# A store with addition that waits for the ones in flight only at an expert's first tile

### Which function is being tuned?

```python
x = x + jnp.tanh(g_xattn[0]) * _L0_xattn_ref(_layernorm(x), ctx_2048)
x = x + jnp.tanh(g_ffn[0]) * _L0_ffn_ref(_layernorm(x), ...)
x = x + jnp.tanh(g_xattn[1]) * _L1_xattn_ref(_layernorm(x), ctx_2048, ...)
x = x + jnp.tanh(g_ffn[1]) * _L1_ffn_ref(_layernorm(x), ...)

def _L1_ffn_ref(x, gate_weight, ...):            # E, TOP_K = 8, 2
    routing_weights, selected = jax.lax.top_k(probs, TOP_K)
    routing_weights = routing_weights / routing_weights.sum(-1, keepdims=True)
    gup = jnp.einsum('th,eho->teo', xf, gate_up_proj) + ...lora...
    gates, h = jnp.split(gup, 2, axis=-1)
    h = jax.nn.silu(gates) * h
    out = jnp.einsum('tei,eih->teh', h, down_proj) + ...lora...
    out_sel = jnp.take_along_axis(out, selected[:, :, None], axis=1)
    y = jnp.einsum('tkh,tk->th', out_sel, routing_weights)
```

### What does the change do?

A table `meets`, made on the chip, says for each tile whether its store has to wait for the stores in flight: 16 where it must, 0 where not. It is 16 at an expert's first tile, and at its last tile where the filling rows name the tile's own tokens. GpSimd reads the number into a register and waits for `meets` plus the count that the buffer's earlier store has given in any case. The first four stores are waited for as before. The filling rows of a tile now name tokens that did not choose the expert, wherever at most 128 of the first 256 tokens chose it (before: only for experts with under 128 tokens); the tiles left over name rows apart from each other. For this a small product and a copy of its result (`near_count`) are added, and seven steps on VectorE. ScalarE looks up the first four row numbers before it waits for the scatters. The declarations are left out below.

```diff
@@ -1875,6 +1877,9 @@
         pe.matmul(bank[:, n:2 * n], self.before, self.both.rearrange("p t e -> p (t e)"), start=True, stop=False)
         pe.matmul(bank[:, n:2 * n], self.ones, self.earlier[:, 0:TT, :].rearrange("p t e -> p (t e)"),
                   start=False, stop=True).then_inc(self.ranked.sem, 1)
+        if b == 0:
+            pe.matmul(bank[:, 2 * n:2 * n + E], self.ones, self.earlier[:, 2, :], start=True,
+                      stop=True).then_inc(self.near_counted.sem, 1)
 
     def tensor_counts(self, pe, counts):
         pe.matmul(counts, self.ones, self.earlier[:, TT, :], start=True, stop=True).then_inc(self.ranked.sem, 1)
@@ -1951,8 +1957,9 @@
         dve.wait_ge(self.ranked.sem, self.ranked.at(b if b < B - 1 else B))
         if b == 0:
             dve.tensor_tensor(self.near, bank[:, n:n + 2 * E].rearrange("p (t e) -> p t e", t=2),
-                              self.token[:, 0:2].unsqueeze(2).to_broadcast([P, 2, E]),
-                              ALU.subtract).then_inc(steps.sem, 1)
+                              self.token[:, 0:2].unsqueeze(2).to_broadcast([P, 2, E]), ALU.subtract)
+            dve.wait_ge(self.near_counted.sem, self.near_counted.at(0))
+            dve.tensor_copy(self.near_count, bank[:, 2 * n:2 * n + E]).then_inc(steps.sem, 1)
             dve.wait_ge(steps.sem, step.next())
         dve.tensor_tensor(self.rank, bank[:, n:2 * n].rearrange("p (t e) -> p t e", t=TT),
                           self.first.unsqueeze(1).to_broadcast([P, TT, E]), ALU.add).then_inc(self.ranks_read.sem, 1)
@@ -2015,6 +2025,7 @@
         dve.wait_ge(self.numbered.sem, self.numbered.at(1))
         dve.tensor_copy(self.column[:, :], self.column_i[:, :])
         dve.tensor_copy(self.tile[:, :], self.tile_i[:, :])
+        dve.tensor_scalar(self.spare_rows[:, :], self.tile_i[:, :], float(-PAIRS // P), float(P), ALU.add, ALU.mult)
         dve.tensor_tensor(self.lower[:, :, :], r.number.unsqueeze(1).to_broadcast([P, E, E]),
                           r.number.unsqueeze(2).to_broadcast([P, E, E]), ALU.is_le)
 
@@ -2038,7 +2049,7 @@
         dve.tensor_tensor(self.past[:, :, :], self.upto[:, :].unsqueeze(1).to_broadcast([P, NT, E]),
                           self.tile[:, :].unsqueeze(2).to_broadcast([P, NT, E]), ALU.is_le).then_inc(sem, 1)
         dve.wait_ge(sem, step.next())
-        dve.tensor_reduce(self.expert[:, :], self.past[:, :, :], AX.X, ALU.add)
+        dve.tensor_reduce(self.raw[:, :], self.past[:, :, :], AX.X, ALU.add)
         dve.tensor_tensor(self.skipped[:, :, :], self.past[:, :, :],
                           self.tiles[:, :].unsqueeze(1).to_broadcast([P, NT, E]), ALU.mult).then_inc(sem, 1)
         dve.wait_ge(sem, step.next())
@@ -2048,10 +2059,10 @@
         dve.wait_ge(sem, step.next())
         dve.tensor_scalar(self.used[:, :], self.used[:, :], float(P), None, ALU.mult).then_inc(sem, 1)
         dve.wait_ge(sem, step.next())
-        dve.scalar_tensor_tensor(self.row_i[:, :], self.expert[:, :], float(REGION), self.used[:, :],
+        dve.scalar_tensor_tensor(self.row_i[:, :], self.raw[:, :], float(REGION), self.used[:, :],
                                  ALU.mult, ALU.add).then_inc(sem, 1)
         dve.wait_ge(sem, step.next())
-        dve.tensor_scalar(self.expert[:, :], self.expert[:, :], float(E - 1), None, ALU.min).then_inc(sem, 1)
+        dve.tensor_scalar(self.expert[:, :], self.raw[:, :], float(E - 1), None, ALU.min).then_inc(sem, 1)
         dve.wait_ge(sem, step.next())
         dve.tensor_scalar(self.high[:, 0, :], self.expert[:, :], 3.0, -3.0, ALU.is_ge, ALU.mult)
         dve.tensor_scalar(self.high[:, 1, :], self.expert[:, :], 6.0, -3.0, ALU.is_ge, ALU.mult).then_inc(sem, 1)
@@ -2089,13 +2100,13 @@
                                 start=t == 0, stop=t == 1)
         ins.then_inc(self.spares_found.sem, 1)
 
-    def vector_pads(self, dve, counts, bank):
+    def vector_pads(self, dve, bank):
 
 
         r, step, sem = self.router, self.step, self.steps.sem
         slot = r.token[:, 0:1]
         dve.wait_ge(self.spares_found.sem, self.spares_found.at(0))
-        dve.tensor_scalar(self.few[:, :], counts, float(P), None, ALU.is_lt).then_inc(sem, 1)
+        dve.tensor_scalar(self.few[:, :], r.near_count, float(P), None, ALU.is_le).then_inc(sem, 1)
         dve.wait_ge(sem, step.next())
         dve.scalar_tensor_tensor(self.few[:, :], bank[:, 0:E], slot, self.few[:, :], ALU.subtract,
                                  ALU.mult).then_inc(sem, 1)
@@ -2111,6 +2122,21 @@
         dve.wait_ge(sem, step.next())
         dve.tensor_scalar(self.pad[:, :], self.pad[:, :], self.spared[:, 0:1], None, ALU.add).then_inc(sem, 1)
         dve.wait_ge(sem, step.next())
+        dve.scalar_tensor_tensor(self.meets[:, :], self.raw[:, :], float(E), self.spare_rows[:, :], ALU.is_equal,
+                                 ALU.mult).then_inc(sem, 1)
+        dve.wait_ge(sem, step.next())
+        dve.tensor_tensor(self.pad[:, :], self.pad[:, :], self.meets[:, :], ALU.add).then_inc(sem, 1)
+        dve.wait_ge(sem, step.next())
+        dve.tensor_tensor(self.changed[:, 1:NT], self.raw[:, 1:NT], self.raw[:, 0:NT - 1], ALU.not_equal)
+        dve.tensor_scalar(self.changed[:, NT:NT + 1], self.raw[:, 0:1], 0.0, None, ALU.is_ge).then_inc(sem, 1)
+        dve.wait_ge(sem, step.next())
+        dve.scalar_tensor_tensor(self.meets[:, 1:NT], self.pad[:, 1:NT], slot, self.changed[:, 2:NT + 1],
+                                 ALU.is_equal, ALU.mult).then_inc(sem, 1)
+        dve.wait_ge(sem, step.next())
+        dve.tensor_tensor(self.meets[:, 1:NT], self.meets[:, 1:NT], self.changed[:, 1:NT], ALU.max).then_inc(sem, 1)
+        dve.wait_ge(sem, step.next())
+        dve.tensor_scalar(self.meets_i[:, 1:NT], self.meets[:, 1:NT], 16.0, None,
+                          ALU.mult).then_inc(self.meets_made.sem, 1)
 
 
 def stage_experts(K, rows, split, out):
@@ -2200,19 +2226,28 @@
                     route.pool_scatter(pool, b, n, rows)
             pool.wait_ge(route.kept.sem, route.kept.at(B - 1))
 
+            pool.wait_ge(plan.meets_made.sem, plan.meets_made.at(0))
+
             def add_rows(i):
 
+                if i >= YB:
+                    meets = pool.value_load(plan.meets_i[0:1, i:i + 1], min_val=0, max_val=16)
                 pool.wait_ge(index_made.sem, index_made.at(i))
                 pool.wait_ge(y_out.sem, y_out.at(i))
-                if i:
-                    wait_stored(pool, i - 1)
+                for j in range(max(i - YB + 1, 0), i):
+                    if j < YB:
+                        wait_stored(pool, j)
+                    else:
+                        pool.wait_ge(y_stored[j % YB].sem, meets + 16 * (j // YB))
+                        pool.sem_inc(K.apart, 1)
                 pool.indirect_dma_start(
                     out=out, out_offset=bass.IndirectOffsetOnAxis(ap=index[:, i:i + 1], axis=0),
                     in_=y[:, i % YB, :], in_offset=None, compute_op=ALU.add).then_inc(y_stored[i % YB].sem, 16)
 
             for i in range(NT):
                 add_rows(i)
-            wait_stored(pool, NT - 1)
+            for i in range(NT - YB, NT):
+                wait_stored(pool, i)
 
         @block.scalar
         def _(act):
@@ -2220,8 +2255,10 @@
                 route.scalar_norm(act, end, t)
             route.scalar_exp(act, end)
 
-            def load_x(i):
-                at = act.value_load(plan.row_i[0:1, i:i + 1], min_val=0, max_val=ROWS - P)
+            def look_up(i):
+                return act.value_load(plan.row_i[0:1, i:i + 1], min_val=0, max_val=ROWS - P)
+
+            def load_x(i, at):
                 if i >= XB:
                     act.wait_ge(x_turned.sem, x_turned.at(i - XB))
                     act.wait_ge(index_made.sem, index_made.at(i - XB))
@@ -2255,10 +2292,11 @@
                                scale=share[:, i:i + 1]).then_inc(y_out.sem, 1)
 
             act.wait_ge(plan.made.sem, plan.made.at(0))
+            found = [look_up(i) for i in range(AHEAD)]
             for n in range(2):
                 act.wait_ge(route.scattered[n].sem, route.scattered[n].at(B * TT - 1))
             for i in range(AHEAD):
-                load_x(i)
+                load_x(i, found[i])
             x_split(0)
             for i in range(NT):
                 if i + 1 < NT:
@@ -2268,7 +2306,7 @@
                     y_copy(i - 1)
                 h_split(i)
                 if i + AHEAD < NT:
-                    load_x(i + AHEAD)
+                    load_x(i + AHEAD, look_up(i + AHEAD))
             y_copy(NT - 1)
 
         @block.vector
```

More of the change, by code:

```diff
@@ L1722, in __init__ @@
         self.token_i, self.token, self.near = take(T, dt=I32), take(T), take(2, E)
+        self.near_count = take(E)
         assert table.used <= KT * HG * DH
@@ L1741, in __init__ @@
         self.ranked = Signal(K, "r_ranked")
+        self.near_counted = Signal(K, "r_near_counted")
         self.ranks_read = Signal(K, "r_ranks_read")
@@ L2000, in __init__ @@
```

(7 more changed lines are left out.)

### What does the profiler show before the change?

One profiled execution on the slowest core, in us unless ns is written; L12 is line 12 of the kernel. 1 busy time (PEld: TensorE's weight loads), 2 busy tenths in 40 slices (PEclk: granted clock), 3 DMA queues, 4 the chain that ended last, 5 costly groups with the idle time before them and its releaser, 6 DMA issues. The chain is left out here.

```text
span 1812.8 us, 27847 instructions
## 1 busy us (share of the span) xinstructions
PE 1585.2 (87%) x8466; PEld 1331.3 (73%) x8466; DVE 1164.6 (64%) x2609; ACT 772.7 (43%) x1629; POOL 541.0 (30%) x486
## 2 busy tenths in 40 slices
PE   5587666999995999999999999999999994897782
PEld 3465555787784888888888888888888874776661
DVE  7677837644425778777777877777777775442331
ACT  3443425344343545454545545454555540332221
POOL 2678531210101422333223332233211324122222
PEclk8788888999997999999999999999999996899896
DMA  3232142999995232231222312222000217667643
GB/s 139 117 139 107 55 157 82 181 177 178 180 178 119 78 99 79 85 112 63 94 80 88 110 65 96 88 93 77 16 11 24 106 71 278 210 161 210 149 81 42
DMA packets 154368, 202.72 MB, mean 112 GB/s; under 512 B 8993, under 2 KB 101537, under 8 KB 151985
## 3 DMA queue, kind: packets, MB, share of 16 engines
q1 hardware_dynamic: 140496, 172.74, 36.7%
q0 software_dynamic: 8176, 18.68, 5.5%
q10 hardware_dynamic: 5616, 10.31, 2.0%
HBM read 96.09 MB, written 105.61 MB: 111 GB/s over the span
## 5 line engine op out<-in xcount | busy, mean ns | idle before, releaser
L1372 ACT ACTIVATE prob<-p_s,a_bias,q_rs 128x512 f32<-128x512 f32 x256 | 199.0, 777 | 39.2 <-DVE a_bias L1445 38.9
L1380 ACT ACTIVATE pt_hi<-p_t 128x512 fp32r<-128x512 f32 x256 | 152.8, 597 | 72.2 <-PE p_t L1594 72.2
L1438 DVE TENSOR_REDUCE neg_max<-p_s 128x1 f32<-128x512 f32 x256 | 174.3, 681 | 3.1 <-PE p_s L112 2.7
L1459 DVE TENSOR_TENSOR pt_lo<-p_t,pt_hi 128x512 fp32r<-128x512 f32 x256 | 174.7, 682 | 0.3 <-ACT pt_hi L1380 0.3
L1276 POOL TENSOR_TENSOR q_rs<-q_ms,power 128x4 f32<-128x4 f32 x64 | 75.3, 1177 | 308.0 <-DVE q_ms L1433 308.0
L110 PE MATMUL p_o<-pt_hi,v_in 128*128 128x256 f32 x512 | 154.2, 301 | 1.2 <-issue 1.0
L1594 PE MATMUL p_t<-ident,prob 128*128 128x128 f32 x1024 | 153.9, 273 | 0.6 <-DVE prob L1454 0.5
L112 PE MATMUL p_o<-pt_hi,v_in 128*128 128x256 f32 x512 | 143.4, 280 | 0.0
L111 PE MATMUL p_o<-pt_lo,v_in 128*128 128x256 f32 x512 | 142.8, 279 | 0.0
L1594 PEld LDWEIGHTS p_t<-ident,prob 128*128 128x128 f32 x1024 | 122.6, 141 | 18.7 <-DVE prob L1454 1.9
L1428 DVE SCALAR_TENSOR_TENSOR q_lo<-p_q,qw,q_hi 128x512 fp32r<-128x512 f32 x64 | 48.1, 751 | 136.3 <-ACT q_sq L1366 136.3
(11 more groups left out here) (302 smaller groups left out, 4391.9 us busy)
## 6 DMA issues: line engine op xcount, KB each, us to landing
expert_rows<-f_zeros SPq DMA_DIRECT2D x16, 2322.0 KB, 34.5
e_w<-expert_weights SPq DMA_DIRECT2D x8, 3072.0 KB, 12.7
expert_weights<-m_hi SPq DMA_DIRECT2D x48, 256.0 KB, 2.1
expert_weights<-m_raw SPq DMA_DIRECT2D x48, 256.0 KB, 2.4
normed_rows<-expert_rows ACTq DMA_DIRECT2D x39, 258.0 KB, 2.8
keys_split<-k_out SPq DMA_DIRECT2D x4, 2048.0 KB, 6.4
values_split<-v_out SPq DMA_DIRECT2D x4, 2048.0 KB, 11.7
k_in<-keys_split SPq DMA_DIRECT2D x16, 512.0 KB, 4.9
```

The lines of the kernel that those rows point to most:

```text
L1372: act.activation(prob[:, u % 4, :], score_bank(it, u)[:, :], ACT.Exp, bias=bias[:, u:u + 1], scale=q_rs[:, u // TT % 2, u % TT:u % TT + 1] ...
L1380: act.activation(pt_hi[:, u // 2 % 2, :, (u % 2) * P:(u % 2 + 1) * P], p_t[u % 2][:, :].rearrange("p (t n) -> p t n", t=TT), ACT.Copy).the ...
L1438: dve.tensor_reduce(neg_max[:, u:u + 1], score_bank(it, u)[:, :], AX.X, ALU.max, negate=True).then_inc(max_made.sem, 1)
L1459: dve.tensor_tensor(pt_lo[:, u // 2 % 2, :, (u % 2) * P:(u % 2 + 1) * P], p_t[u % 2][:, :].rearrange("p (t n) -> p t n", t=TT), f32(pt_hi[ ...
```

### How long did it take before?

| what | before |
|---|---|
| time, median of 3 runs | 1813.18 us |
| time of the profiled execution | 1814.58 us |
| span of the profiled execution | 1812.8 us |
| PE busy | 1585.2 us (87%) |
| DVE busy | 1164.6 us (64%) |
| ACT busy | 772.7 us (43%) |
| POOL busy | 541.0 us (30%) |
| share of the span in the chain that ended last, DMA out<-e_y,e_index | 9% |
| first and last issue of a store with addition | 1552.8 us and 1803.1 us |

### What did the forecast say?

Waiting stores set the end; with the change TensorE sets the pace. 30.5 tiles at 5.2 us end at 1749, plus 2.6 and 9.7: 1761 us span, 1763 timed; with 2 us for a boundary store, 1766 us, range 1753 to 1786.

### Did it help?

New time over old: 0.9747, so faster.

| | before | with the change |
|---|---|---|
| time, median | 1810.11 us (4 runs, 1806.78 to 1815.32) | 1766.66 us (4 runs, 1758.66 to 1768.19) |
| ratio | | 0.9747, 95% interval 0.9712 to 0.9782 |
| span of the profiled execution | 1812.8 us | 1756.9 us |
| TensorE's first and last product on y | 1550.2 and 1783.6 us | 1549.4 and 1744.8 us |
| last store issued | 1803.1 us | 1747.2 us |

The kernel is 2.5% faster.

A forecast was written before the change was run, and what follows sets the result against it.

The forecast's parts named there:

- The stores set the end and held TensorE through the y buffers: Last stage before the change: one store every 6.6 us, last issued 19.5 us after TensorE's last product; TensorE waited 27.7 us.
- About eight stores still wait, 5 to 11 us each, and the four buffers take it up: Last stage: only the first few stores and about eight first tiles wait; the others go out behind 1.55 us of issue.
- Nothing moves before 1590 us: Start of the last stage: by 1590 TensorE had done 8.5 tiles, and that part stays as it was.
- 5.2 us a tile once TensorE sets the pace: TensorE in the last stage: 166 products, 24 to a tile, in 36 us at full clock; applied to the other 30.5 tiles.
- The last product at 1749 us, then 2.6 and 9.7 us: Kernel's end: last products at 1749 instead of 1783.6, 2.6 us to the store, 9.7 to the span's end: 1761 us.
- A register load and more waits per store, hidden: GpSimd's added work per store, hidden while a store takes under 5.2 us; six VectorE steps before tile 1, about 2 us.
- Look-ups before the scatters land give 1 us: Before the first tile loads: row numbers looked up before the scatters land give about 1 us back.
- The way to the other side: stores and tile loads slow each other in the DMA engines: Last stage: 39 stores land no faster than in single file, TensorE waits for x, end near 1825 us; chance of slower 0.02.

### Why was the prediction right, and where its steps were off?

The kernel became faster because the stores with addition no longer run in single file. In single file a store cost its issue, its landing and the start of the next, 5.4 to 6.7 us as a rule (7.5 once) and 10 to 12 us while expert weights were loading, 6.6 us on average, where TensorE needs 4.8 us for a tile. What shows it is the changed kernel with one constant changed so that every store waits: 0.9999 of the time before (0.9979 to 1.0020), while the change as it is gives 0.9747 and 0.9763 on two chips. Of the gain, 38.0 us in one profile and 31.2 in the other are a shorter stretch of products, and 17 us are the last store, which now follows the last product in 2.4 us instead of 19.5.

The forecast was 1766 us, between 1753 and 1786; measured were 1766.66 us, and 1765.88 on a second chip. The cause was the one forecast; that the total came so close is in part luck, as the pace of a tile was taken too long and the crowded tile loads were left out. Point by point, with two profiles of the changed kernel, of 1756.9 and 1765.3 us:

- **The stores set the end and held TensorE through the y buffers.** Right. TensorE's 27.7 us of waiting for the split of h came down to 1.4, and the last store from 19.5 us behind the last product to 2.4. With every store waiting both were back (26.0 and 19.3 us).
- **About eight stores still wait, 5 to 11 us each, and the four buffers take it up.** Right in what it did to TensorE, too dear in the single waits. Behind the fifth store, nine stores left later than the usual 1.2 us behind their copy on their own account: in the first profile four of them, among the weight loads, 8 to 11 us behind it and the other five only 1.6 to 1.9. ScalarE stood once, 3.6 us, for a buffer there, and not at all in the second. The margin is not wide: with every second store waiting the queue reached 23 us behind the copies and 10 us of it were left at the end.
- **Nothing moves before 1590 us.** Off by 2.8 us: the eighth copy of y came at 1588.48 us instead of 1591.23, since the tiles began 0.8 us earlier and TensorE's first wait for a tile load ended sooner (1567.7 us for 1569.6).
- **5.2 us a tile once TensorE sets the pace.** The term was right as an average and wrong as what it was taken for. It came from a stretch of 36 us that had a wait of 3.3 us for a tile load in it. Undisturbed tiles take 4.79 us; the average from the eighth copy of y to the last was 5.06 us in one profile and 5.28 in the other. The rest are waits for tile loads, 8.5 and 11.6 us behind that copy, and the clock behind them. With 4.79 us for each of its 30.5 tiles the sum would have come to about 1754 us, an estimate. So TensorE's pace is not the whole limit, as the step had it: without any stores the stretch of products takes 186.9 us instead of 202.2, and with tiles loaded six ahead instead of four 185.1, and the kernel 1746.83 us instead of 1765.88.
- **The last product at 1749 us, then 2.6 and 9.7 us.** 1744.8 and 1753.3 us in the two profiles, either side of it; then 2.3 to 2.4 and 9.7 us. The 2.6 us were read from the first of a tile's two last-pass products; from the second it was 1.9 us at the first tile, and some 0.4 us of new waits per store came on top.
- **A register load and more waits per store, hidden.** Right: a store that waits for none in flight follows its copy by 1.12 to 1.2 us. The very first store, with no look-up and no wait for another, follows in 0.80, and the seventh, with two of the three waits against the register, in 1.0; so the new instructions cost 0.3 to 0.4 us of 4.8. The VectorE steps before tile 1 delayed the second split by 1.4 us against the first (4.1 us for 2.75), while TensorE was still busy with tile 0.
- **Look-ups before the scatters land give 1 us.** Right in size: 4.2 us from the last scatter to the first load with them put back, 3.1 to 3.6 without. What the forecast did not have: the last eight scatters start 2.9 us later against the first eight, as the router's 32 products ahead of them ran at clock 0.50 and took 6.8 us for 3.9, and they land about 2 us sooner. The two nearly cancel.
- **The way to the other side: stores and tile loads slow each other in the DMA engines.** It did happen, at a fraction of the price: the median landing of a tile load from 1640 to 1700 us went from 2.7 to 5.3 us (2.8 in a like stretch without any stores), and six tiles of lead, which take the tile loads out of TensorE's way, win 19 us. Not all of these are the change's doing: two of the four waits for tile loads, 7.0 us, stood in the kernel before too, and the other two are new. It was priced as a reversal only and left out of the sum; the too long pace of a tile stood in for it, which is why the total came out.

On the crowding, the Trainium skill ("DMA: Bandwidth & Descriptors", section "Queues, rings and completion order") has each DMA engine take turns packet by packet between the queues that have work. The trace agrees in kind: tile loads, weight loads and stores come from three queues, and all three land later together. On the clock, "TensorE: Matmul & The Clock Gate" in the Trainium skill (section "HAM oscillation — how this bites in real kernels") describes a wait for a DMA after which the products start at the low level. The trace agrees: clock 0.50 in the 5 us behind the 4.11 us wait.

### What carries over to other kernels?

Where stores wait for each other for the sake of order, compare the pitch of the waited store, with its landing as it is while other traffic runs, against the pace of what feeds it; if it is longer, keep the wait only where two stores can meet. It need not go from every store: with the wait taken from every second one almost the whole gain stayed, but the queue was still there at the end. And once the single file is gone, look at what was hidden by it: the faster pace made the loads late, and a lead of six tiles instead of four, one constant, was worth 19 us more.

### What did the runs show of the hardware that was not expected?

- A wait of 4.1 us for a load cost TensorE 6.9 us: the copies of y around it are 11.71 us apart instead of 4.79. In the 5 us behind it 14 products went through at clock 0.50, where 27 do at 1.00. Another wait, of 3.2 us, cost 3.4.
- How far the landing of a store with addition of 128 rows of 2 KB depends on the other traffic: over all 39 the median is 4.8 us in the changed kernel and 5.0 in single file, but from 1640 to 1700 us, beside three weight loads, 9.7 and 5.6 us; the longest took 15.4.
- How far such stores slow other queues: beside three weight loads a tile load of 258 KB landed in 5.3 us in the median with the overlapping stores, and in 2.8 with the stores left out; the weight loads in 13.2 and 10.6.
- A look-up and three waits against a value in a register, each with a semaphore increment, put a store 1.12 to 1.2 us behind its copy, where the first store, without any of them, came 0.80 us behind; with two such waits it was 1.0.
